# Weight loads of the prologue reordered, and three of them issued later

### What is the reference?

```python
x = L0_attn_x                                   # (8, 8192, 1024) float32
xn = _layernorm(x, axis=-1)
# attention part: projections, a gated scan over time, output projection
params = (xn @ Wp + bp).reshape(B, T, 3, 1024);  u = xn @ Wu + bu
s = sigmoid(w_t) * (s * tanh(k_t) + u_t) + (1 - sigmoid(w_t)) * s    # scan over T
y_attn = ys @ Wo + bo
# slot part: routing, 64 slots updated once over the whole sequence
h = gelu(concat([xn, mean(slot_init)]) @ w1 + b1)
alpha = softmax of the top 8 of (h @ w2 + b2) / (abs(tau) + 0.1)
S_new = GRU(alpha-weighted mean of xn, slot_init; Wih, Whh)
q, k, v = S_new @ wq + bq, S_new @ wk + bk, S_new @ wv + bv
slot_values = layernorm(S_new + attention(q, k, v)) @ wvp + bvp
y_slot = (alpha @ slot_values) @ wo + bo
return x + y_attn + y_slot
```

### What was edited?

The small loads (slots, b2), then w1t and w2, now come first on GpSimd's queue, and Wp and Wu after them. Wo, wq and wk leave the list that everything waits for. They are issued after the eight `w1s` loads, and TensorE waits for them ahead of the first output projection. VectorE no longer waits for the weight loads ahead of its first operation.

```diff
     gload = [
+        lambda g: g.dma_start(out=t.s0_bf[:], in_=t.i_slot[:]),
+        lambda g: g.dma_start(out=t.b2_r[:], in_=t.i_b2[None, :]),
+        lambda g: g.dma_start(out=t.w1t_sb[:],
+            in_=t.i_w1t_pk.rearrange("p (k f) -> p k f", k=8)),
+        lambda g: g.dma_start(out=t.w2_sb[:],
+            in_=t.i_w2_pk.rearrange("p (k f) -> p k f", k=4)),
         lambda g: g.dma_start(out=t.Wp_sb[:],
             in_=t.i_Wp_pk.rearrange("p (k f) -> p k f", k=8)),
         lambda g: g.dma_start(out=t.Wu_sb[:],
             in_=t.i_Wu_pk.rearrange("p (k f) -> p k f", k=8)),
+    ]
+    for i, fn in enumerate(gload):
+        P.dma("gp", fn, "sg", event=("wload",) if i == len(gload) - 1 else None)
+    gload2 = [
         lambda g: g.dma_start(out=t.Wo_sb[:],
             in_=t.i_Wo_pk.rearrange("p (k f) -> p k f", k=8)),
-        lambda g: g.dma_start(out=t.w1t_sb[:],
-            in_=t.i_w1t_pk.rearrange("p (k f) -> p k f", k=8)),
-        lambda g: g.dma_start(out=t.w2_sb[:],
-            in_=t.i_w2_pk.rearrange("p (k f) -> p k f", k=4)),
         lambda g: g.dma_start(out=t.wq_sb[:],
             in_=t.i_wq_pk.rearrange("p (k f) -> p k f", k=8)),
         lambda g: g.dma_start(out=t.wk_sb[:],
             in_=t.i_wk_pk.rearrange("p (k f) -> p k f", k=8)),
-        lambda g: g.dma_start(out=t.s0_bf[:], in_=t.i_slot[:]),
-        lambda g: g.dma_start(out=t.b2_r[:], in_=t.i_b2[None, :]),
     ]
-    for i, fn in enumerate(gload):
-        P.dma("gp", fn, "sg", event=("wload",) if i == len(gload) - 1 else None)
...
     P.wait("ve", ("tauabs",))
     P.wait_all_dma("ve", ("cload",), "sx")
-    P.wait_all_dma("ve", ("wload",), "sg")
...
     for r in regs4:
         release(r, ("biash",))
+    for i, fn in enumerate(gload2):
+        P.dma("gp", fn, "sg", event=("wload2",) if i == len(gload2) - 1 else None)
...
     def wo_block(ph):
+        if ph == 0:
+            P.wait_all_dma("pe", ("wload2",), "sg")
```

### What does the profiler show before the change?

One profiled execution on the slowest core, in us unless ns is written; L12 is line 12 of the kernel. 1 busy time (PEld: TensorE's weight loads), 2 busy tenths in 40 slices (PEclk: granted clock), 3 DMA queues, 4 the chain that ended last, 5 costly groups with the idle time before them and its releaser, 6 DMA issues.

```text
span 1857.7 us, 20893 instructions; the slowest of 8 cores (1847.1 to 1857.7 us)
## 1 busy us (share of the span) xinstructions
PE 1517.4 (82%) x7221; PEld 667.6 (36%) x7221; DVE 750.4 (40%) x1359; ACT 568.4 (31%) x926; POOL 26.6 (1%) x54
## 2 busy tenths in 40 slices
PE   0079989899898998989989899898934358999998
PEld 0034434444444443434444344444411123333333
DVE  0036355463554645546455464545601212222222
ACT  0233515234252352523525234252201122111110
POOL 0100000000000000000000000000021000000000
PEclk9999989999999999999999899999956579989989
DMA  9901120202302022030220302201189345555555
GB/s 152 186 7 51 41 91 1 91 31 61 91 1 91 35 57 91 1 91 36 56 91 1 91 29 63 91 1 46 46 140 164 65 113 207 190 214 181 191 195 204
DMA packets 42679, 166.52 MB, mean 90 GB/s; under 512 B 4290, under 2 KB 5458, under 8 KB 41682
## 3 DMA queue, kind: packets, MB, share of 16 engines
q1 hardware_dynamic: 36178, 134.29, 21.6%
q0 software_dynamic: 6400, 30.89, 10.4%
HBM read 128.68 MB, written 67.11 MB: 105 GB/s over the span
## 4 chain that ended last, share of the span: by engine, by line
PE 69%; DMA 10%; DVE 9%; issue 5%; DVEq 3%; ACT 2%; another core or an unknown queue 1%; ACTq 0%; POOL 0%; POOLq 0%
PE psA L1031 7%; PE psA L485 6%; PE psC L494 6%; PE psC L489 6%; PE psA L489 6%; PE psB L494 6%; PE psB L485 6%; PE psA L555 4%; PE psA L347 3%; PE psC L1031 3%; PE psB L1031 3%; PE psB L555 3%; DVEq L102 3%; DMA sb_Wu_sb<-Wu_pk 2%; DMA sb_WT<-Wih_pk 2%
## 5 line engine op out<-in xcount | busy, mean ns | idle before, releaser
L19 ACT ACT_TABLE_LOAD x83 | 106.5, 1283 | 393.3 <-PE psA L555 376.8
L525 DVE SCALAR_TENSOR_TENSOR sb_a_sb<-sb_g_sb,sb_s_sb 128x512 f32<-128x512 f32 x128 | 88.6, 692 | 292.2 <-ACT sb_s_sb L510 292.2
L537 DVE TENSOR_TENSOR_SCAN sb_ys_bf<-sb_a_sb,sb_ys_bf,sb_b_sb 128x512 bf16<-128x512 f32 x120 | 154.0, 1283 | 9.7 <-issue 0.9
L1031 PE MATMUL psA<-sb_wo_sb,sb_z_f 128*128 128x512 bf16 x512 | 137.8, 430 | 20.3 <-ACT sb_z_f L1000 18.5
L1046 DVE TENSOR_TENSOR sb_prd<-psA,sb_prd 128x1024 f32<-128x1024 f32 x32 | 39.2, 1224 | 262.8 <-DMA sb_prd<-out 163.7
L347 PE MATMUL psA<-sb_Wo_sb,sb_ys_bf 128*128 128x512 bf16 x512 | 121.7, 387 | 27.2 <-DVE sb_x_sl L375 27.2
L485 PE MATMUL psA<-sb_xn_f,sb_Wp_sb 128*128 128x512 bf16 x512 | 121.1, 379 | 0.0
L494 PE MATMUL psB<-sb_xn_f,sb_Wu_sb 128*128 128x512 bf16 x512 | 121.0, 379 | 0.0
L494 PE MATMUL psC<-sb_xn_f,sb_Wu_sb 128*128 128x512 bf16 x512 | 121.0, 379 | 0.0
L489 PE MATMUL psA<-sb_xn_f,sb_Wp_sb 128*128 128x512 bf16 x512 | 121.0, 379 | 0.0
L489 PE MATMUL psC<-sb_xn_f,sb_Wp_sb 128*128 128x512 bf16 x512 | 121.0, 379 | 0.0
(11 more groups left out here) (224 smaller groups left out, 1883.5 us busy)
## 6 DMA issues: line engine op xcount, KB each, us to landing
sb_x_sl<-x SPq DMA_DIRECT2D x32, 1024.0 KB, 7.7
out<-sb_x_sl SPq DMA_DIRECT2D x32, 1024.0 KB, 4.5
sb_prd<-out SPq DMA_DIRECT2D x16, 2048.0 KB, 11.0
out<-sb_prd SPq DMA_DIRECT2D x32, 1024.0 KB, 4.4
sb_WT<-Wih_pk POOLq DMA_DIRECT2D x12, 512.0 KB, 8.7
sb_whh_pp<-Whh_pk POOLq DMA_DIRECT2D x12, 512.0 KB, 8.8
sb_Wp_sb<-Wp_pk POOLq DMA_DIRECT2D x1, 4096.0 KB, 30.4
sb_Wu_sb<-Wu_pk POOLq DMA_DIRECT2D x1, 2048.0 KB, 42.4
```

Source lines behind the costliest of these rows:

```text
L19: return eng.add_instruction(mybir.InstLoadActFuncSet(name=eng.bass.get_next_instruction_name(), act_func_set_id=idx, ins=[], outs=[]))
L525: P.op("ve", lambda v, pp=pp: v.scalar_tensor_tensor(t.a_sb[:], t.g_sb[:, pp, :], -2.0, t.s2_sb[:, pp, :], ALU.mult, ALU.mult))
L537: P.op("ve", lambda v, j=j, init=init: v.tensor_tensor_scan(t.ys_bf[:, j, :], t.a_sb[:], t.b_sb[:], init, ALU.mult, ALU.add), inc="sve", e ...
L1031: P.op("pe", lambda e, i=i, f=f, k=k, ps=ps, p2=p2: e.matmul(ps[:, f * 512:(f + 1) * 512], t.z_f[:, p2 % 2, k, i * 128:(i + 1) * 128], t.w ...
```

### What were the times without the change?

| what | before |
|---|---|
| timed executions, us | 1891.49 and 2038.49 (median 1964.99) |
| the profiled execution's own time, us | 1859.2 |
| its span, slowest core, us | 1857.7 (cores 1847.1 to 1857.7) |
| TensorE busy | 1517.4 us, 82% |
| VectorE / ScalarE busy | 750.4 us, 40% / 568.4 us, 31% |
| GpSimd's queue of weight loads | 30.89 MB, 10.4% of 16 engines' span |
| SyncE's queue | 134.29 MB, 21.6% |
| mean granted TensorE clock | 0.93 of full speed |

### Faster or slower?

Faster: a run takes 0.86% less time than it did.

| what | before | changed |
|---|---|---|
| median of all timed executions, us | 1864.46 (10) | 1847.59 (11) |
| ratio, 95% interval | | 0.9914 [0.9901, 0.9928] |
| the profiled execution's own time, us | 1859.2 | 1846.66 |
| span of its slowest core, us | 1857.7 (core 3) | 1845.1 (core 1) |
| mean of its eight spans, us | 1853.3 | 1837.0 |

The kernel is 0.9% faster: 0.0086 of 1864.46 us is 16.0 us, with the interval 13.4 to 18.5 us. In some executions of any kernel here, two or four cores run at a lower granted clock and the whole takes longer; the ratios leave out those that lie over some 1.5% (28 us) above the fastest, the medians do not.

The account below looks back on a forecast made before the run. Transfers were taken to bound the start, TensorE the run from 122 us on. 13.1 + 6.5 - 4.6 = 15 us less of the profiled 1859.2 us gave 1844 us; the prediction was 1846 us, range 1831 to 1880 us.

Parts of the forecast that it names:

- The main cause: In the prologue, TensorE's and VectorE's first work waits for nine weight loads; taking three out saves 15 us of 1859.2 us.
- Size of the removed part: On the weight-load queue before the first work: Wo's 13.1 us plus about 6.5 us for wq and wk, about 19.6 us earlier.
- What the removal consists of: At the kernel's start: the first work waits for the last of nine weight loads on one queue, until 72.9 us.
- I give back 4.6 us: On SyncE's queue: some six constants still to come when Wu lands, in two rounds of 2 to 4 us; 4.6 us lost.
- What follows keeps its length: After the first wait: the chain of eight w1s loads, 75.44 to 97.3 us, then variance and first normalisation, keeps its length.
- The moved loads cost nothing: Behind the w1s chain: issued near 80 us, all landing near 100 to 105 us, before Wo's first read at 175.6 us.
- The way in which it could have ended slower: Moved loads are starved or overtake w1s loads; prologue or first Wo product waits their whole 20 us, giving 1879 us.
- From 122 us on TensorE is the bound for the rest of the run: After the prologue: TensorE, not transfers, bounds the kernel from 122 us to the end.

### Why was the prediction right, and which steps of it were not?

**The main cause.** The prediction was that 15 us of 1859.2 would go, since Wo, wq and wk (3 MB) leave the queue ahead of the first work. 16.0 us went (ratio 0.9914 [0.9901, 0.9928]). The main cause is the one that it named: the first work no longer stands behind those 3 MB, and TensorE's first transposes start 19.4 us earlier on the mean of the eight cores. With only the three loads moved and the old order kept, the ratio was 0.9888 [0.9817, 0.9959]; with only the new order and all nine loads waited for, it was 1.0005 [0.9957, 1.0053].

**Size of the removed part: right.** Wo's 13.1 us and 6.5 us for wq and wk by Wo's rate made 19.6 us. On the mean of eight cores the first transposes went from 74.1 to 54.7 us, 19.4 us earlier (54.3 us and 19.8 us in a second profile of the changed kernel).

**What the removal consists of: only half named.** The prediction spoke of the wait for the last weight load, and of SyncE's constants as a small tail. In the kernel before, the constants had landed only 1.7 us ahead of the last weight load (71.18 and 72.91 us on the slowest core). So not waiting for the three loads is worth next to nothing by itself: issued directly behind Wu and not waited for, the first transposes started at 72.6 us and the ratio was 1.0018 [0.9965, 1.0071]. The first work needs fourteen constants of at most 32 KB too, and beside the big loads a 4 KB constant took 57.1 us to land, until 72.0 us. Two things have to come out from behind the 3 MB. One is the constants: with the three loads still directly behind Wu, but the constants ahead of all weight loads, the first work waited for Wu alone (70.71 us on core 0, and Wo landed after it). The other is the w1s loads, which GpSimd issues behind the big ones: in that same run they went out only at 86.16 us, the first product came 19.3 us after the transposes, and the kernel was slower than before, 1.0043 [1.0016, 1.007]. The change moves the three loads behind both.

**"I give back 4.6 us" for the constants: wrong place, nearly the right size.** The prediction expected some six constants still to come when Wu lands, and took 4.6 us off. With the first transposes 19.4 us earlier, nothing was lost there. A constant did release the start on all eight cores, but when Wu had landed (52.4 us on core 1) only the last one was still to be issued, at 52.71 us, and the transposes started at 55.31 us; a tail of that kind was there before as well.

**"What follows keeps its length": the step that failed.** From the first transposes to the last w1s product it was 24.2 us (98.3 - 74.1) before and 28.0 us (82.7 - 54.7) after, 3.9 us more before rounding; in the second profile of the changed kernel it was 26.8 us (81.1 - 54.3), 2.7 us more. Most of it, 3.7 of the 3.9 us, had come by the third product (14.4 us against 18.1 us). The reading is this. The x loads go out as soon as SyncE is through with the constants, now about 4 us ahead of the first w1s load (53.1 and 57.45 us on core 1) where it had been 7 us (67.2 and some 74.7 us), so the w1s loads met more of the 4 MB of x. That x holds the w1s loads was tried: with the second phase's 2 MB of x held back, the last w1s product came at 77.0 us instead of 82.7 us (81.1 us in the second profile), 22.8 us after the transposes. That the 3 us less of a head start is what made the chain longer is argued and was not tried alone. So the net of the prologue is 98.3 - 82.7, 15.6 us (17.1 us by the second profile). That is close to the 15 forecast by luck: a loss of 4.6 us that did not come and one of 3 to 4 us that was not foreseen cancelled.

**From there to the end.** The first Wo product comes 17.0 us earlier (165.6 to 148.7 us, unrounded 16.99), 1.4 us more than the prologue gave, which is less than two profiles of one kernel differ by. Some 0.9 us of it is TensorE's clock. On four cores before (1, 2, 5 and 6) and one after (1) the first eight matmuls of the projections took 3.0 to 3.6 us, and on the others 1.7 to 1.9 us. From the last w1s product to the first Wo product those four cores took 68.6 us on the mean and the other four 66.1 us, so three such cores fewer of eight make 0.9 us. On core 1 of the changed kernel, the first eight took 3.41 us and the next eight 1.73 us in the chain:

```profile
107.65 3.41 PE psA L490 x8
111.06 1.73 PE psA L494 x8
```

and its windows (the third column from the end is the granted clock):

```profile
95.00:107.00 12.00, 10.59 (x46) 4.40 (x46) 0.00 (x0) 4.03 (x5) 0.00 (x0) 1.00 0.58 96
107.00:111.00 4.00, 4.00 (x19) 1.66 (x17) 0.78 (x5) 1.76 (x2) 0.00 (x0) 0.57 0.01 4
111.00:115.00 4.00, 4.00 (x20) 1.76 (x18) 0.00 (x0) 0.35 (x1) 0.00 (x0) 1.00 0.00 0
```

After 10.59 busy us of 12 at the full 2.4 GHz, the granted clock is 0.57 for 4 us (mostly the 1.2 GHz level) and full again after that. On the other seven cores it was 1.00 in the same 4 us. The second profile of the changed kernel has three cores with such a start, and that of the old order with the three loads late has none, so I count it as chance and not as the change's. The slowest core alone, 1857.7 to 1845.1 us, shows 12.6 us, and the means of the eight spans, 1853.3 and 1837.0 us, show 16.3 us. The slowest core of the changed kernel was the one with the slow start, but that costs some 2.5 us; why it ended 8 us above its mean is not shown.

**The moved loads cost nothing: right, with a wrong number.** Wo was issued at 79.90 us on core 1 and landed 17.8 us later, at 97.7 us, and wk at 104.0 us (82.85 + 21.1). The forecast was 100 to 105 us. But Wo is not first read at 175.6 us: that row of the chain was a later tile. The first product started at 163.4 us on that core, and at 150.6 us on core 1 after, which leaves 46.6 us to spare after wk. The way in which it could have ended slower, with the w1s loads or the first Wo product waiting for the moved loads, did not come about here. That w1s loads can be held so is real: with the constants first and the three loads issued ahead of w1s, the first product came 19.3 us after the transposes instead of 11.8 us.

**"From 122 us on TensorE is the bound for the rest of the run": not everywhere.** In the kernel before, TensorE was busy 38 to 59% between 1347 and 1533 us, in the slot update. The sum did not rest on it, since the change moves nothing there.

**VectorE's lifted wait.** In the changed kernel VectorE's first operation was released by ScalarE at 55.47 us, 0.16 us after TensorE's own start, so its old wait for the weights would have been over. With the new order and all nine loads waited for by TensorE, VectorE's wait was lifted too, and the ratio was 1.0005. It wasn't tried alone.

### What carries over to other kernels?

A load that nobody waits for can still be on the path: ask what is issued behind it on its queue and what small loads run beside it on others, and move it behind both. Then follow the shift to the next stage, because transfers that are set free earlier meet each other in a new way; here 3.9 of 19.4 us were lost so (2.7 of 19.8 us in the second profile). And read the first user of a moved tile from its own rows, not from the chain, which may show a later one.

### What did the runs show of the hardware?

A small load on SyncE's queue beside big casting loads on GpSimd's. The DMA issues of the run with the constants first, core 0:

```profile
sb_bk_c<-bk_pk SPq DMA_DIRECT2D x1, 1.0 KB, 1.7
sb_lng_c<-lng_pk SPq DMA_DIRECT2D x1, 4.0 KB, 1.6
sb_lnb_c<-lnb_pk SPq DMA_DIRECT2D x1, 4.0 KB, 2.7
```

The same three loads took 59.4, 63.0 and 57.1 us beside the big ones. That is a factor of 20 and more, and the whole of the fourteen took under 10 us with no other load under way.

The page "DMA: Bandwidth & Descriptors" of the Trainium skill says (section on queues, rings and completion order) that each DMA engine takes its queues in turn and drains a whole packet of one before it goes to the next. The trace agrees in that small loads of one queue wait beside big ones of another: these three took 37.8 to 47.4 us on the eight cores of the changed kernel, and 57.1 to 63.0 us with Wo, wq and wk directly behind Wu, core 0. Whether such turns alone make up these times, and what decides the length of a turn, no run here shows. In the old order with the three loads late, the same three took 1.6 to 7.5 us, but no work started earlier for it: constants issued in the first 6 us took up to 48.4 us on core 1 and held the semaphores, so these three were issued only from 45.41 us on.

The w1s loads of 128 KB landed in a median of 3.0 to 3.2 us each in the kernel before, by core, and 3.5 to 4.6 us in the changed one; the first, beside the x loads, took 9.51 us on core 1 of the changed kernel. The chain of that core runs through the eight of them, in two buffers, from 57.45 us to the last product at 82.46 us, so they are the next thing to try in this prologue.
